# Rotary rotation of queries and keys: from a tile and its column-swapped twin for two heads to even-column and odd-column tiles for four heads

## What was changed

Rotation is organised by groups of four heads (two units) instead of pairs. An `R` tile now holds 32 even (or 32 odd) dimensions of each of four heads, 128 rows. Even and odd tile of a chunk are each multiplied by cosine and by sine on DVE (four multiplications a chunk), and POOL forms the even result by a subtraction and the odd by an addition (two a chunk). A group has four chunks, so a unit rotates two chunks: 4 `R` tiles instead of 8, 8 multiplications as before, 4 sums as before, 2 casts of 1024 columns instead of 4 of 512, 4 low halves as before. The plan, the steps of the POOL and ACT work, and the prologue's list are rewritten. Copies go head by head, three at a time, with semaphores for each slot and head; each reads 32 partitions of 4 KB and writes 64 rows of 2 KB. The `M` tile becomes a transpose, and the scale moves into DVE's read. In `f1` the up weights are half as wide. In the prologue the first scores are issued six items before the end of the list.

```diff
-        ROT_SUM, ROT_HI, ROT_LO = (5, 7, 11, 13), (6, 8, 12, 14), (7, 9, 13, 15)
+        SUMS, CASTS, LOWS = {1: (6, 1), 7: (7, 0), 9: (7, 1), 15: (8, 0)}, {2: 6, 10: 7}, {3: (6, 0), 5: (6, 1), 11: (7, 0), 13: (7, 1)}
-            "aa aaa aT Tmrb rb Prbb rbb Pbbb bb rbbb rbb rccn rc ccc cc cc".split())}
+            "aa aaaa Tm Tbb r rPb Pbb bbbb bb bbbb bcn cccc r rcc cc c".split())}
-        before = [letters[c].pop(0) for c in "rrrrrrrrssssaaaaaassaaaaaassaaaambbbbbbbbbb"]
+        before = [letters[c].pop(0) for c in "rrrrrrrrrraaaaaarraaaaaarraaaambbbbbbbbbb"]
...
-                        if i == 0 and hd == 0:
-                            pe.wait_ge(s_sq, (w + 1) * 96)
-                            pe.wait_ge(s_sk, (w + 1) * 96)
+                        if i == 0:
+                            pe.wait_ge(s_sq[slot][hd], (w // 2 + 1) * 48)
+                            pe.wait_ge(s_sk[slot][hd], (w // 2 + 1) * 48)
...
-                        last = nc.tensor.matmul(bank[:, 0:P], mm[:, hd, :], ident_64th[:], start=True, stop=True)
+                        last = nc.tensor.transpose(bank[:, 0:P], mm[:, hd, :], ident[:])
...
                     for n, item in enumerate(before):
                         misc(item, 0, 0, n, n % 2)
-                    for s in range(2):
-                        scores(0, 0, s, 0)
-                        scores(0, 0, s, 1).then_inc(s_s, 1)
+                        if n == len(before) - 6:
+                            for s in range(2):
+                                scores(0, 0, s, 0)
+                                scores(0, 0, s, 1).then_inc(s_s, 1)
...
-                        nc.vector.tensor_tensor((ra, rb)[sw][:, c % 2, :], bank, cs[:, sw, 512 * half_:512 * half_ + 512],
-                                                ALU.mult).then_inc(s_mr, 1)
+                        nc.vector.tensor_tensor(ra[:, c % 2, i, :], bank, cos, ALU.mult)
+                        nc.vector.tensor_tensor(rb[:, c % 2, 1 - i, :], bank, sin, ALU.mult).then_inc(s_mr, 1)
...
+                def rot_hi(c):
+                    act.wait_ge(s_rc, 2 * (c + 1))
+                    group, kind = c // 4, (c // 2) % 2
+                    if kind == 0 and group >= 2:
+                        for done in s_sq[0] + s_sq[1]:
+                            act.wait_ge(done, (group - 1) * 48)
+                    if kind == 1 and group >= 1:
+                        for done in s_sk[0] + s_sk[1]:
+                            act.wait_ge(done, group * 48)
+                    b_, h_ = buffer_of(c)
+                    nc.scalar.copy(r_hi[:, b_, :, h_], rc[:, c % 2]).then_inc(s_rh, 1)
...
-                    if left >= 2:
-                        sp.wait_ge(s_s, (u + 1) * STEPS)
-                        stack(u + 2, k)
+                    if left >= 2:
+                        sp.wait_ge(s_s, u * STEPS + 8)
+                        stack(u + 2, k, 0, 0)
+                        if u % 2 == 1:
+                            stack(u + 2, k, 0, 1)
                     if left >= 1:
                         max_row(1 - k, 0, n + read_by(("M", 1, 0, 0), left))
+                    if left >= 2:
+                        if u % 2 == 0:
+                            stack(u + 2, k, 0, 1)
+                        sp.wait_ge(s_s, (u + 1) * STEPS)
+                        stack(u + 2, k, 1, 1)
+                        stack(u + 2, k, 1, 0)
```

More of the change, by code:

```diff
@@ L33 @@
 UNITS = B * PAIRS
+GROUPS = UNITS // 2
+HALF = H * DH // 2
 EPS = 1e-5
@@ L46, in rope_tables @@
     sin = np.concatenate([np.sin(freqs), np.sin(freqs)], -1)[:, ::2]
[L47 to L50, removed]
+    return np.stack([np.tile(cos.T[:DH // 2], (4, 1)), np.tile(sin.T[:DH // 2], (4, 1))], 1).astype(np.float32)
 def up_columns(wq, wk):
-    swap = np.arange(H * DH) ^ 1
-    four = np.stack([w[:, i] for w in (np.transpose(wq), np.transpose(wk)) for i in (np.arange(H * DH), swap)], 1)
+    four = np.stack([np.transpose(w)[:, i::2] for w in (wq, wk) for i in range(2)], 1)
     return np.concatenate([four, four], 0)
@@ L624, in turn @@
                                                     ALU.mult).then_inc(s_gw, 1)
-                            if first and k in (11, 13):
-                                up_low(pool, 2 * t + (k - 11) // 2)
+                            if first and k == 11:
+                                up_low(pool, t)
                     if first:
@@ L948, in items, with buffer_of, rotation_read @@
         def items(s, left):
-            return [i for i in plan[s] if i[1] <= left]
+            u = UNITS - 1 - left
+            return [i for i in plan[s] if (2 * u + i[1] < CHUNKS if i[0] == "R" else i[1] <= left)]
         def read_by(item, left):
             return [i for s in range(STEPS) for i in items(s, left)].index(item) + 1
+        def buffer_of(c):
+            return ((c // 4) % 2, 2)[(c // 2) % 2], slice(512 * (c % 2), 512 * (c % 2) + 512)
+        def rotation_read(c):
+            if c < 7:
+                return read_before[("R", c, 0, 1)]
+            u = (c - 7) // 2
+            n = len(before) + sum(len(items(s, UNITS - 1 - v)) for v in range(u) for s in range(STEPS))
+            return n + read_by(("R", c - 2 * u, 0, 1), UNITS - 1 - u)
         def run_units(prologue, unit):
@@ L1215, in low, with rot_sum, rot_lo @@
                                             ALU.subtract).then_inc(s_pp, 1)
[L1217 to L1226, removed]
-                def prologue():
[L1229 to L1232, removed]
-                                rot_lo(w, c)
+                def rot_sum(c, i):
+                    pool.wait_ge(s_mr, rotation_read(c))
+                    if c >= 2:
+                        pool.wait_ge(s_rl, 2 * (c - 1))
+                    nc.gpsimd.tensor_tensor(rc[:, c % 2, i, :], ra[:, c % 2, i, :], rb[:, c % 2, i, :],
+                                            (ALU.subtract, ALU.add)[i]).then_inc(s_rc, 1)
+                def rot_lo(c, i):
+                    pool.wait_ge(s_rh, c + 1)
+                    if c == 4:
+                        pool.wait_ge(s_rl, 2 * c)
+                    b_, h_ = buffer_of(c)
+                    nc.gpsimd.tensor_tensor(r_lo[:, b_, i, h_], rc[:, c % 2, i, :], r_hi[:, b_, i, h_],
+                                            ALU.subtract).then_inc(s_rl, 1)
+                def prologue():
+                    for c in range(6):
+                        for i in range(2):
+                            rot_sum(c, i)
+                        if c >= 4:
+                            for i in range(2):
+                                rot_lo(c, i)
+                    rot_sum(6, 0)
                 def unit(u, k, left, n, par):
@@ L1247, in _, with stack @@
             def _(sp):
[L1248 to L1261 removed]
+                def stack(w, slot, hd, kind):
+                    group, head = w // 2, 2 * (w % 2) + hd
+                    sp.wait_ge(s_rh, 4 * group + 2 * kind + 2)
+                    sp.wait_ge(s_rl, 2 * (4 * group + 2 * kind + 2))
+                    b_ = buffer_of(4 * group + 2 * kind)[0]
+                    hi, lo = (t[32 * head:32 * head + 32, b_].rearrange("p c n -> p (c n)") for t in (r_hi, r_lo))
+                    if kind == 0:
+                        moves = (("Q1", 0, hi), ("Q1", 64, lo), ("Q2", 0, hi))
+                    else:
+                        moves = (("K1", 0, hi), ("K1", 64, hi), ("K2", 0, lo))
+                    for name_, row, src in moves:
+                        sp.dma_start(qk[name_][row:row + 64, slot, hd, :], src).then_inc((s_sq, s_sk)[kind][slot][hd], 16)
                 def max_row(slot, hd, read):
```

104 lines of the change are left out of this document (43 added, 61 removed).

## The computation

```python
x = x + 0.5 * ffn(layernorm(x))
x = x + attention(layernorm(x))
x = x + 0.5 * ffn(layernorm(x))
```

```python
c_q = h @ w_down_q.T;  c_kv = h @ w_down_kv.T            # 64 latents each
q = heads(c_q @ w_up_q.T);  k = heads(c_kv @ w_up_k.T);  v = heads(c_kv @ w_up_v.T)
# rotation, on q and on k, over all 64 dimensions of a head:
e, o = xr[..., 0::2], xr[..., 1::2]
rot = stack([e * cos - o * sin, e * sin + o * cos], axis=-1).reshape(xr.shape)
attn = softmax(q @ k.T / 8);  out = (attn @ v) @ w_out.T + residual
```

## Where the time went without the edit

| | us |
|---|---|
| median of three runs (1790.68 to 1792.49) | 1791.26 |
| the profiled execution | 1791.68 |
| its span, from first to last instruction | 1789.9 |
| of that PE busy | 1652.9 |
| DVE busy | 1508.4 |
| POOL busy | 1316.2 |
| ACT busy | 1238.2 |

### One profiled run, no edit

How to read it: one execution, slowest core, us unless ns; L and a number is a source line. 1 busy time by engine, 2 the same in 40 slices (tenths; PEclk the granted TensorE clock), 3 DMA queues, 4 the chain that set the end, 5 groups by cost and what they waited for, 6 DMA issues and landing times. The chain is left out here.

```text
span 1789.9 us, 48884 instructions
## 1 busy us (share of the span) xinstructions
PE 1652.9 (92%) x19376; PEld 1062.1 (59%) x19376; DVE 1508.4 (84%) x3091; ACT 1238.2 (69%) x1747; POOL 1316.2 (74%) x922
## 2 busy tenths in 40 slices
PE   3999766999999999999999999999999999966999
PEld 2666532666666666666666666666666666644666
DVE  4888897999999999999999999999999999856763
ACT  3343353888888888888888888887888888863332
POOL 1455424888888888888888888888888888752545
PEclk9899877999999999999999999999999999997999
DMA  6233203111111122111111112211111111102334
GB/s 196 92 103 104 59 1 71 37 37 37 37 38 37 41 51 55 37 38 37 37 37 37 37 39 50 55 41 38 37 37 37 37 38 37 37 2 78 119 108 125
DMA packets 65346, 97.22 MB, mean 54 GB/s; under 512 B 11488, under 2 KB 23776, under 8 KB 64864
## 3 DMA queue, kind: packets, MB, share of 16 engines
q1 hardware_dynamic: 62320, 93.23, 20.0%
q10 hardware_dynamic: 2800, 0.85, 0.2%
HBM read 41.23 MB, written 2.36 MB: 24 GB/s over the span
## 5 line engine op out<-in xcount | busy, mean ns | idle before, releaser
L1214 POOL TENSOR_TENSOR area<-area 128x1024 f16<-128x1024 f32 (+1 forms) x512 | 833.0, 1645 | 159.8 <-ACT area L1182 137.7
L1108 DVE TENSOR_REDUCE area<-ps 128x1 f32<-128x512 f32 x1024 | 668.7, 685 | 60.1 <-PE ps L988 52.3
L1180 ACT ACTIVATE area<-ps 128x1024 f16<-128x1024 f32 x512 | 524.6, 1025 | 233.8 <-PE ps L1015 232.9
L1034 PE MATMUL ps<-cv_all,area 128*128 128x64 f16 x4096 | 458.9, 195 | 0.0
L1032 PE MATMUL ps<-cv_all,area 128*128 128x65 f16 x4096 | 457.0, 193 | 1.5 <-POOL area L1214 1.5
L1036 PE MATMUL ps<-cv_all,area 128*128 128x65 f16 x4096 | 455.6, 193 | 0.0
L1034 PEld LDWEIGHTS ps<-cv_all,area 128*128 128x128 f16 x4096 | 381.2, 97 | 86.2
L1032 PEld LDWEIGHTS ps<-cv_all,area 128*128 128x128 f16 x4096 | 384.0, 97 | 51.7 <-POOL area L1214 1.4
L1014 PE MATMUL ps<-area 128*128 128x512 f16 x1024 | 390.5, 381 | 18.5 <-DVE area L1132 17.7
L988 PE MATMUL ps<-area 128*128 128x512 f16 x1024 | 394.5, 386 | 8.6 <-DMA area<-area 5.4
L1015 PE MATMUL ps<-area 128*128 128x512 f16 x1024 | 389.2, 380 | 0.0
(11 more groups left out here) (161 smaller groups left out, 2433.3 us busy)
## 6 DMA issues: line engine op xcount, KB each, us to landing
area<-area SPq DMA_DIRECT2D x384, 128.0 KB, 2.3
area<-f_w_rows_in_dram SPq DMA_DIRECT2D x128, 256.0 KB, 3.3
xg<-in_x SPq DMA_DIRECT2D x4, 512.0 KB, 7.2
area<-in_wup SPq DMA_DIRECT2D x1, 2048.0 KB, 10.4
out_x<-xg SPq DMA_DIRECT2D x3, 512.0 KB, 4.9
cs<-in_rope SPq DMA_DIRECT2D x1, 1024.0 KB, 11.1
area<-area SPq DMA_DIRECT2D x64, 2.0 KB
area<-in_wo ACTq DMA_DIRECT2D x1, 512.0 KB, 6.7
```

What stands on the lines that cost most here:

```text
L1034: nc.tensor.matmul(o[:, 0:DH], p_hi[:, s % 4, c:c + P], latents[:, DH + 1:CV], start=False, stop=False, skip_group_check=True)
L1108: nc.vector.tensor_reduce(mx[:, hd, kh, qt:qt + 1], bank, AX.X, ALU.max).then_inc(s_mr, 1)
L1180: nc.scalar.activation(p_hi[:, s % 4, :], sc, ACT.Exp, scale=0.125).then_inc(s_e16, 1)
L1214: nc.gpsimd.tensor_tensor(p_lo[:, s % 4, c0:], src[:, (s // 2) % 2, :], p_hi[:, s % 4, c0:], ALU.subtract).then_inc(s_pp, 1)
```

## Measured

Faster: a run takes 1.4% less time than it did.

The changed kernel takes 1766.20 us (median of four runs, 1765.53 to 1768.62) against 1790.97 for the kernel before in the same comparison: ratio 0.9863, 95% interval 0.9848 to 0.9877, 24.8 us faster. The profiled execution has a span of 1764.1 us, 25.8 less than before's.

The account below looks back on a forecast made before the run. PE was taken to set the pace, with DVE close behind. 28 units at 1.4 us (39.2) plus 6.7 for the last units, less 9.5 for the prologue, gave -36.4 and a forecast of 1755 us, range 1741 to 1776.

Parts of the forecast that it names:

- DVE becomes the bound: Rival: in steady units DVE sets the pace, saving 0.85 us a unit; 1770 us, chance 0.22.
- PE, 38.8 us alone: Steady units: four fewer `R` tiles (1.7 us) and the cheaper `M` tile (0.2) take PE from 40.7 to 38.8 us.
- Unit 30: Kernel before: this unit rotates nothing and is 3.34 us shorter, near PE's 3.4, read as PE setting the pace.
- The unit, 39.3: Steady unit: 38.8 us plus pair differences and about 0.3 for handing over, put at 39.3, 1.4 less than before.
- the sentence on the wait for `low`: Steady units: PE's wait for DVE's `low`, five times and 2.5 us in unit 29, stays as it was.
- The step that compares the engines by pairs of steps: Steady units: pairs 8-9, 12-13, 0-1, with one `R` tile, some 0.1 us longer on DVE; steps 5 to 7 reversed.
- Units 28 to 31, -6.7: Last units: less rotation and cheaper `M` tiles save 2.8, 3.5 and 0.4 us, 6.7 in all.
- Prologue, +9.5: Before the first scores: unit 0's copies wait for all four heads' chunks, 9.5 us longer, between +3 and +12.
- f1, 0: In `f1`: narrower ACT casts and four dropped POOL subtractions lie in idle time, gaining zero, at most 6.8 us.
- Copies, 0: Twelve copies a unit as before, still landing 2.3 us after issue despite reading 32 partitions; cost nothing.
- the slower rival: Step 2: ACT's cast waits for late key copies, delaying exponentials and PE; 1825 us at 5 us each, chance 0.06.
- ACT and POOL, 0: Steady units: wider ACT casts and POOL's same eight operations cost nothing while the unit is above 37 us.

Follow-up runs that it names:

- the fastest kernel: Changed kernel with `low` first in steps 4, 6 and 12 and behind the first misc tile in other even steps: 1747.48 us, ratio 0.9751.

## Looking back

### Why the prediction was right, and where it was off

The direction and the range held, and of the mechanism the half that says PE's work counts: PE's four `R` tiles a unit are gone, DVE has as many instructions as before (530 in eight units, busy 36.3 us a unit instead of 37.0), and with the matmuls issued twice the kernel is slower than before. That PE alone sets the pace didn't hold. The result, 1766, lies between the forecast of 1755 and the case called "DVE becomes the bound", 1770. The miss is 11 us. One term, the unit, is off by 28 x 0.53 = 14.8; 2.5 of it are given back by luck, with the earlier start of the stage, and 1.1 by the prologue.

- **PE, 38.8 us alone.** The tiles are gone as counted. But the run with the matmuls issued twice shows what they are worth here: 1.11 of 1.72 us. Unit 30, on which the forecast leaned, had given 3.34 of 3.4; in it DVE lost its load at the same time, so it priced both engines together and not PE. That was a misreading of a good row. The trace after bears it out: half of the `R` tiles are gone, and a unit with rotation is still 2.99 us longer than one without, 0.35 less than before. The 38.8 itself was a unit's length less some work, waits included, and not PE's time: the run with one multiplication less took 38.59.
- **The unit, 39.3.** Measured 39.83. The failed step is the sentence on the wait for `low`: "this wait is one of order and latency in the short steps, not of DVE's load, and it stays". The first half, order and latency, is right, and that it stays is not (the list of signs says "unchanged or longer", but the sum has no price for longer): the plan has new steps (4 and 12) with a lone `R` tile, whose two multiplications stand ahead of `low`, and PE's waits for it went from five to eight a unit. Putting `low` ahead of them brought the unit to 39.29, and the same rule made the kernel before slower. The step that compares the engines by pairs of steps misread the plan too: steps 8 and 9 and steps 0 and 1 hold no `R` tile, and 12 and 13 hold two. The term "0.3 for handing over" should have been 0.8. The figure of 39.85 for a DVE-bound unit came out by accident: DVE is not the bound, since moving two tiles off its full stretch changed nothing.
- **Units 28 to 31, -6.7.** Measured -6.8.
- **Prologue, +9.5.** Measured +8.4 to unit 0's first `OT` read, and the first scores at 304.5 instead of near 310. The last low half came 20.5 us after the first multiplication, not the 23 that I took. The terms as they stand, 12.4 and 4 x 2.5, add up to 22.4 at most (283.4 and not 286), so the 284 taken was above its own bound. What they stand for was different as well. All four low halves met a POOL addition, but DVE lost time in the first only (2.34 against 1.21 to 1.29 us); in the other three it was POOL's additions that took longer, 7.00 us for four and 3.40 for two against 4.93 for four. And DVE stood 1.34 and 1.14 us for ACT's casts, for which the sum had no term. The early scores gave less than the 3 counted.
- **f1, 0.** The stage of units began 2.5 us earlier. The spread of that start, 258.6 to 261.0 us in three traces with the old `f1` and 258.5 to 262.2 in eleven with the new, doesn't let a gain be told from none, and no run separates it.
- **Copies, 0.** They land in 2.7 us (2.5 to 4.4) against 2.3 before. They cost 0.4 us more each; the shape (32 partitions of 4 KB read) and the times of issue changed together, and no run separates them. In the units no engine waits for one; in the prologue the first `A` tile does. The Trainium skill (SBUF — State Buffer, "Door 1: The DMA port swizzle") gives 32 and 64 partitions the same bandwidth. The trace is 0.4 us a copy off that, about half of the 0.75 that the opposite reading in the prediction would have added. ACT's cast of step 2 waited for no copy, so the slower rival did not come.
- **ACT and POOL, 0.** True of after. But the cover was thin: ACT's exponentials came onto the path as soon as `low` stood first in step 12 and two `A` tiles had left step 11.

Open: no experiment separates steps 4 and 12. No experiment tries the new order of the `A`, `M`, `OT` and `OP` tiles by itself; of the 0.54 us that units without rotation gained, the `M` tile explains about 0.13, and the rest is unexplained. And what still holds the fastest kernel's unit at 39.1 us is argued from waits alone.

### What to carry to other kernels

When two in-order engines hand tiles to each other through two banks, neither need be "the bound": measure the price of a microsecond on each by adding or removing work, and take a natural experiment in the trace only for the mix of engines that it changes. When a tile comes to cost its reader twice as much, look at once at what stands behind it in the reader's order and who waits for that; an instruction whose inputs are ready belongs in front of the one whose input is late. Try it in the kernel at hand, for here it gave 13.6 us after the change and cost 4.9 before it. A step that looks overfull may be the cover of a third engine's work, here ACT's exponentials behind four `A` tiles.

### What the runs showed of the hardware

A copy between SBUF tiles that reads 32 partitions of 4 KB and writes 64 rows of 2 KB lands in 2.7 us (median of 384 in the trace after), and one that reads 64 partitions of 2 KB in 2.3 (median of 384 in the trace before); that the shape makes the difference isn't isolated. In the prologue after, a DVE subtraction with both inputs in SBUF overlapped a POOL addition four times, and each time one of the two took longer. Once it was DVE: 2.34 us, where both began at 264.72. Three times, where DVE's began first, it was POOL: two of the four additions from 269.53 and one of the two from 277.88, which took 7.00 and 3.40 us together at 1.23 us each undisturbed, while DVE's took 1.21 to 1.29.
